# Cross-attention with a routed expert layer: loads of the prologue reordered, twelve buffers for the expert blocks, tail reordered

## What was changed

It is made in seven places.

- The two masks come in one array and one transfer. The output bias is loaded to three rows instead of all 128, behind the others; the value bias has a semaphore of its own. SyncE waits for Wv before it loads batches 2 to 7, and ScalarE issues Wv, the other contexts and Wo only when the first context has landed, with a small exponential ahead of that wait. ScalarE copies the turned x before it makes the mask table.
- GpSimd splits one pair of experts in each of eight iterations, instead of two pairs in each of the first two and one in the next four.
- The rows and the experts of the blocks are loaded to registers four at a time, on SyncE and TensorE.
- Twelve block buffers instead of eight: the four new ones lie in the query tiles and, for results, in the tiles of Wq and Wk; their first use waits for the last scores.
- The block arithmetic has one operation less, a triangular matrix with the diagonal in place of a sum and an addition. In the last iteration it stands behind the normalisation.
- For the second group its part for the experts stands two blocks behind its part for the rows.
- GpSimd's second store stands behind the last reciprocal root.

```diff
...
-def xattn_moe_kernel(nc, x, ctx_in, attn_mask, key_mask, Wq, Wk, Wv, Wo, bq_bk, bv, bo,
+def xattn_moe_kernel(nc, x, ctx_in, masks_in, Wq, Wk, Wv, Wo, bq_bk, bv, bo,
...
     B, T, D = x.shape
-    S = key_mask.shape[0] - 8
+    S = ctx_in.shape[3]
...
     EP = E // 2
-    HR = 8
+    HR = 12
+    HS = 8
...
         eb = sb("eb", [E, D])
-        am8 = sb("am8", [P, T], U8)
-        kp8 = sb("kp8", [P, B], U8)
+        am8 = sb("am8", [P, T + B], U8)
...
         trin = sb("trin", [P, E, E])
-        sbk = sb("sbk", [P, E])
...
         bef = sb("bef", [P, NBP[0]])
-        be = sb("be", [P, NB], I32)
-        ra = sb("ra", [P, NB], I32)
-        hb = sb("hb", [P, HR, CW])
-        ob = e_nat[:, 0:HR, :]
+        be = sb("be", [P, 2, 20], I32)
+        ra = sb("ra", [P, 2, 20], I32)
+        hb = sb("hb", [P, HS, CW])
+        q_flat = [q[:, :, :, :].rearrange("p a k t -> p (a k t)").bitcast(F32) for q in (qH, qL)]
+        wqk = [w_nat[:, n, k, :] for n in range(2) for k in range(KC)]
+        HB = [hb[:, i, :] for i in range(HS)] + [q[:, n * CW:(n + 1) * CW] for q in q_flat for n in range(2)]
+        OB = [e_nat[:, i, :] for i in range(HS)] + wqk
...
-        for n in ("d_w0 d_w1 d_w2 d_w3 d_e d_bqk d_mk d_bias d_z0 d_z1 d_c0 d_c1 d_sc0 d_sc1 d_ebs d_ebp "
+        for n in ("d_w0 d_w1 d_w2 d_w3 d_e d_bqk d_mk d_bv d_bias d_z0 d_z1 d_c0 d_c1 d_sc0 d_sc1 d_ebs d_ebp "
...
             sp.dma_start(bqk[:, :, :], bq_bk).then_inc(s("d_bqk"), 16)
-            sp.dma_start(am8[:, :], attn_mask).then_inc(s("d_mk"), 16)
-            sp.dma_start(kp8[:, :], key_mask).then_inc(s("d_mk"), 16)
+            sp.dma_start(am8[:, :], masks_in).then_inc(s("d_mk"), 16)
             load(1)
-            sp.dma_start(bv_b[:, :], bv.partition_broadcast(P)).then_inc(s("d_bias"), 16)
-            sp.dma_start(bo_b[:, :], bo.partition_broadcast(P)).then_inc(s("d_bias"), 16)
+            sp.dma_start(bv_b[:, :], bv.partition_broadcast(P)).then_inc(s("d_bv"), 16)
...
             sp.dma_start(r_nat[:, :, :], router_w.rearrange("(k p) e -> p k e", p=P)).then_inc(s("d_bias"), 16)
+            for n in range(3):
+                sp.dma_start(bo_b[32 * n:32 * n + 1, :], bo.rearrange("(o d) -> o d", o=1)).then_inc(s("d_bias"), 16)
+            sp.wait_ge(s("d_w2"), 16)
...
+            rows = {}
+
             def load_block(j):
-                p = int(j >= NBP[0])
+                p, n = (1, j - NBP[0]) if j >= NBP[0] else (0, j)
+                if n % 4 == 0:
+                    some = range(n, min(n + 4, NBP[p]))
+                    _, values = nc.values_load_multi_w_load_instructions(
+                        ra[0:1, p, some.start:some.stop], (mybir.EngineType.SP,), min_val=0, max_val=E * CAPR - P)
+                    rows.update(zip(some, values))
...
                     sp.wait_ge(s(f"d_o{j % HR}"), 16 * (j // HR))
-                row = sp.value_load(ra[0:1, j:j + 1], min_val=0, max_val=E * CAPR - P)
-                sp.dma_start(hb[:, j % HR, :], rows_d[p][bass.ds(row, P), :]).then_inc(s(f"d_hb{j % HR}"), 16)
+                elif j == HS:
+                    sp.wait_ge(s("p_st"), 2 * NP * B)
+                sp.dma_start(HB[j % HR], rows_d[p][bass.ds(rows[n], P), :]).then_inc(s(f"d_hb{j % HR}"), 16)
...
                                    base=0, pattern=[[1, P]], channel_multiplier=-1).then_inc(n, 1)
-                pool.affine_select(out=tri8[:, :, :], in_=tri8[:, :, :], compare_op=ALU.is_gt, fill=0.0,
+                pool.affine_select(out=tri8[:, :, :], in_=tri8[:, :, :], compare_op=ALU.is_ge, fill=0.0,
...
                 n = s("g_bo")
-                pool.wait_ge(s("d_bias"), 16 * 5)
+                pool.wait_ge(s("d_bias"), 16 * 6)
...
                 pool.indirect_dma_start(out_rows, bass.IndirectOffsetOnAxis(
-                    ap=hb[:, j % HR, C_ID:C_ID + 1].bitcast(U32), axis=0), ob[:, j % HR, :], None,
+                    ap=HB[j % HR][:, C_ID:C_ID + 1].bitcast(U32), axis=0), OB[j % HR], None,
...
                     output_bias()
-                for n in {-1: [0, 1], 0: [2, 3], 1: [4], 2: [5], 3: [6], 4: [7]}.get(i, []):
+                for n in [i + 1] if i + 1 < KC * EP else []:
...
             store_block(0)
-            store_block(1)
             rsqrt2(B - 1)
-            for j in range(2, 6):
+            for j in range(1, 6):
...
                 if b == 0:
-                    pe.wait_ge(s("d_bias"), 16 * 5)
+                    pe.wait_ge(s("d_bias"), 16 * 6)
...
                 if j < NB:
-                    if j in (0, NBP[0]):
-                        pe.wait_ge(s("v_be"), 2 * phase_of_block(j) + 2)
-                    experts[j] = pe.value_load(be[0:1, j:j + 1], min_val=0, max_val=E - 1)
+                    p = phase_of_block(j)
+                    n = j - NBP[0] * p
+                    if n == 0:
+                        pe.wait_ge(s("v_be"), 2 * p + 2)
+                    if n % 4 == 0:
+                        some = range(n, min(n + 4, NBP[p]))
+                        _, values = nc.values_load_multi_w_load_instructions(
+                            be[0:1, p, some.start:some.stop], (mybir.EngineType.PE,), min_val=0, max_val=E - 1)
+                        experts.update((NBP[0] * p + a, v) for a, v in zip(some, values))
...
                         t = pe.transpose(TURN[j % 2][:, k * P:(k + 1) * P],
-                                         hb[:, j % HR, C_HN + k * P:C_HN + (k + 1) * P], identf[:, :])
+                                         HB[j % HR][:, C_HN + k * P:C_HN + (k + 1) * P], identf[:, :])
...
             def masks():
-                act.wait_ge(s("d_mk"), 32)
-                act.activation(amf[:, :], am8[:, :], ACT.Copy, scale=-BIG).then_inc(s("a_mk"), 1)
-                act.activation(kpf[:, :], kp8[:, :], ACT.Copy, scale=-BIG).then_inc(s("a_mk"), 1)
+                act.wait_ge(s("d_mk"), 16)
+                act.activation(amf[:, :], am8[:, 0:T], ACT.Copy, scale=-BIG).then_inc(s("a_mk"), 1)
+                act.activation(kpf[:, :], am8[:, T:T + B], ACT.Copy, scale=-BIG).then_inc(s("a_mk"), 1)
...
             def split_expert_bias():
-                act.wait_ge(s("d_bias"), 16 * 5)
+                act.wait_ge(s("d_bias"), 16 * 6)
...
             act.dma_start(w_nat[:, 0, :, :], Wq).then_inc(s("d_w0"), 16)
+            act.wait_ge(s("c_warm"), 1)
+            act.activation(lc[:, 0, 0:1], warm[:, 0:1], ACT.Exp)
+            act.wait_ge(s("d_c0"), 16)
...
             keys_high(0)
+            x_high(0)
             masks()
-            x_high(0)
...
-            def blocks(p):
-                n, j0 = NBP[p], NBP[0] * p
+            def block_rows(p):
+                n = NBP[p]
+                dn, mn, pl = done[:, 0:n, :], mine[:, 0:n, :], place[:, 0:n, :]
...
                     v.wait_ge(s("a_T"), B)
-                dn, mn, pl = done[:, 0:n, :], mine[:, 0:n, :], place[:, 0:n, :]
...
                 link(v.tensor_tensor(trin[:, :, :], tri8[:, :, :], nblk[:, :].unsqueeze(1).to_broadcast([P, E, E]), ALU.mult))
-                link(v.tensor_reduce(sbk[:, :], trin[:, :, :], AX_X, ALU.add))
-                link(v.tensor_tensor(endb[:, :], sbk[:, :], nblk[:, :], ALU.add))
+                link(v.tensor_reduce(endb[:, :], trin[:, :, :], AX_X, ALU.add))
...
                 link(v.tensor_tensor(pl, pl, mn, ALU.mult))
-                v.tensor_reduce(ra[:, j0:j0 + n], pl, AX_X, ALU.max).then_inc(s("v_be"), 1)
-                link(v.tensor_reduce(bef[:, 0:n], dn[:, :, 1:E + 1], AX_X, ALU.add))
-                v.tensor_scalar(be[:, j0:j0 + n], bef[:, 0:n], float(E - 1), None, ALU.min).then_inc(s("v_be"), 1)
+                v.tensor_reduce(ra[:, p, 0:n], pl, AX_X, ALU.max).then_inc(s("v_be"), 1)
+
+            def block_experts(p):
+                n = NBP[p]
+                link(v.tensor_reduce(bef[:, 0:n], done[:, 0:n, 1:E + 1], AX_X, ALU.add))
+                v.tensor_scalar(be[:, p, 0:n], bef[:, 0:n], float(E - 1), None, ALU.min).then_inc(s("v_be"), 1)
...
                     v.wait_ge(s(f"d_o{m % HR}"), 16 * (m // HR))
-                v.scalar_tensor_tensor(out=ob[:, m % HR, :], in0=PROD[m % 2], scalar=hb[:, m % HR, C_GATE:C_GATE + 1],
-                                       in1=hb[:, m % HR, 0:D], op0=ALU.mult, op1=ALU.add).then_inc(s("v_by"), 1)
+                elif m == HS:
+                    v.wait_ge(s("p_st"), 2 * NP * B)
+                v.scalar_tensor_tensor(out=OB[m % HR], in0=PROD[m % 2], scalar=HB[m % HR][:, C_GATE:C_GATE + 1],
+                                       in1=HB[m % HR][:, 0:D], op0=ALU.mult, op1=ALU.add).then_inc(s("v_by"), 1)
...
             ln1_apply(1)
-            v.wait_ge(s("d_bias"), 16 * 5)
+            v.wait_ge(s("d_bv"), 16)
...
                             hidden_offset(R)
-                        if i == B - 1:
-                            blocks(0)
...
                             normalise(C)
+                        if i == B - 1:
+                            block_rows(0)
```

(10 more changed lines are left out.)

## What the kernel has to compute

```python
# x (8, 256, 256), ctx (8, 120, 256); 16 heads of 16; 8 experts of 256 x 256; all f32
def xattn(query, key, value, ...):
    q, k, v = query @ Wq.T + bq, key @ Wk.T + bk, value @ Wv.T + bv      # split into heads
    scores = einsum('bqhd,bkhd->bhqk', q, k) * SCALE
    scores = where(attn_mask, -inf, scores); scores = where(key_padding_mask, -inf, scores)
    return einsum('bhqk,bkhd->bqhd', softmax(scores), v) @ Wo.T + bo
def ffn(x, ...):
    probs = softmax(hs @ router_w + router_b); idx = argmax(probs); gate = probs[idx]
    expert_out = einsum('th,ehd->ted', hs, expert_w) + expert_b
    return gate * expert_out[idx]
x = x + xattn(layernorm(x), ctx, ctx, ...)
x = x + ffn(layernorm(x), ...)
```

## Baseline

| | before |
|---|---|
| median of 3 runs | 237.38 us (236.34 to 240.28) |
| profiled execution's own time | 236.34 us |
| its span in the profile | 234.5 us |
| TensorE matmul busy | 196.2 us, 84% |
| VectorE busy | 151.6 us, 65% |
| ScalarE busy | 110.5 us, 47% |
| GpSimd busy | 84.3 us, 36% |
| mean granted TensorE clock | 0.96 |
| HBM traffic | 14.46 MB read, 12.37 MB written |

### One profiled run, no edit

How to read it: one execution, slowest core, us unless ns; L and a number is a source line. 1 busy time by engine, 2 the same in 40 slices (tenths; PEclk the granted TensorE clock), 3 DMA queues, 4 the chain that set the end, 5 groups by cost and what they waited for, 6 DMA issues and landing times.

```text
span 234.5 us, 5247 instructions
## 1 busy us (share of the span) xinstructions
PE 196.2 (84%) x1712; PEld 140.6 (60%) x1712; DVE 151.6 (65%) x503; ACT 110.5 (47%) x242; POOL 84.3 (36%) x119
## 2 busy tenths in 40 slices
PE   5589895999999999999999898686977968675940
PEld 1367563666686676676676565354867856554940
DVE  4449687688669769769847848836556684453530
ACT  0555764675684775675665553652442111111200
POOL 6180895040140440430400400402345574554452
PEclk9999999999999999999999999999997788999795
DMA  6999102490000110110010010247324865767410
GB/s 202 313 359 373 54 3 63 158 328 1 0 3 0 48 49 0 46 48 0 33 61 3 27 65 0 90 116 222 131 80 122 244 171 154 202 173 218 124 40 0
DMA packets 15446, 25.34 MB, mean 108 GB/s; under 512 B 2843, under 2 KB 7351, under 8 KB 15418
## 3 DMA queue, kind: packets, MB, share of 16 engines
q1 hardware_dynamic: 11980, 16.78, 23.8%
q0 software_dynamic: 2720, 6.32, 7.2%
q10 hardware_dynamic: 720, 1.91, 2.3%
HBM read 14.46 MB, written 12.37 MB: 114 GB/s over the span
## 4 chain that ended last, share of the span: by engine, by line
PE 53%; DVE 22%; DMA 10%; issue 6%; ACT 3%; POOL 2%; SPq 2%; POOLq 1%; ACTq 0%; DVEq 0%
PE ps L432 12%; DVE nm L1044 7%; PE ps L542 5%; PE ps L502 5%; PE ps L498 5%; PE ps L472 4%; PE ps L513 4%; DMA out_dram<-e_nat,hb 4%; PE ps L426 3%; DMA kp<-in_key_mask_dram 3%; DMA hb<-rows_by_expert 3%; PE ps L476 3%; PE ps L607 3%; PE ps L589 2%; ACT pr L733 2%
## 5 line engine op out<-in xcount | busy, mean ns | idle before, releaser
L733 ACT ACTIVATE pr<-ps 120x512 f32<-120x512 f32 x64 | 33.0, 603 | 18.5 <-PE ps L502 18.5
L1044 DVE TENSOR_REDUCE nm<-ps 128x4 bf16<-128x480 f32 x64 | 37.5, 649 | 5.0 <-PE ps L476 5.0
L363 POOL DMA_INDIRECT out_dram<-e_nat,hb x30 | 29.5, 984 | 29.3 <-DVE e_nat L1084 21.7
L726 ACT ACTIVATE bH<-ps 128x256 fp32r<-128x256 f32 x30 | 11.2, 381 | 44.8 <-PE ps L589 35.5
L349 POOL TENSOR_TENSOR rs<-ve,mhalf 128x2 f32<-128x2 f32 x8 | 5.7, 714 | 67.3 <-DVE ve L928 67.3
L1084 DVE SCALAR_TENSOR_TENSOR e_nat<-ps,hb 128x256 f32<-128x256 f32 x30 | 14.3, 481 | 12.0 <-PE ps L607 11.7
L589 PE MATMUL ps<-identf,hb 128*128 128x128 f32 x60 | 13.8, 317 | 9.6 <-DMA hb<-rows_by_expert 5.9
L1077 DVE TENSOR_TENSOR bL<-ps,bH 128x256 fp32r<-128x256 f32 x30 | 12.6, 423 | 13.0 <-ACT bH L726 9.2
L325 POOL TENSOR_TENSOR rs<-ve,mhalf 128x2 f32<-128x2 f32 x8 | 5.6, 704 | 39.8 <-DVE ve L928 39.7
L358 POOL DMA_INDIRECT rows_by_expert<-xr,slot x16 | 16.2, 1014 | 7.4 <-DVE slot L1013 4.1
L606 PE MATMUL ps<-eL,bH 128*128 x60 | 18.9, 314 | 0.0
(11 more groups left out here) (146 smaller groups left out, 441.2 us busy)
## 6 DMA issues: line engine op xcount, KB each, us to landing
hb<-rows_by_expert SPq DMA_DIRECT2D x30, 257.0 KB
rows_by_expert<-zer SPq DMA_DIRECT2D x2, 2056.0 KB, 10.9
xr<-in_x_dram SPq DMA_DIRECT2D x8, 256.0 KB, 6.7
e_nat<-in_expert_w_dram SPq DMA_DIRECT2D x2, 1024.0 KB, 7.2
ctxs<-in_ctx_dram ACTq DMA_DIRECT2D x1, 840.0 KB, 7.0
out_dram<-e_nat,hb POOLq DMA_INDIRECT x30
w_nat<-in_Wk_dram ACTq DMA_DIRECT2D x1, 256.0 KB, 3.6
w_nat<-in_Wq_dram ACTq DMA_DIRECT2D x1, 256.0 KB, 4.5
```

What stands on the lines that cost most here:

```text
L363: pool.indirect_dma_start(out_rows, bass.IndirectOffsetOnAxis(ap=hb[:, j % HR, C_ID:C_ID + 1].bitcast(U32), axis=0), ob[:, j % HR, :], Non ...
L733: act.activation(pr[:, r, :, :], SC[r][0:S, :], ACT.Exp, scale=SCALE).then_inc(s("a_exp"), 1)
L1044: v.tensor_reduce(nm[:, b % 2, h, :, 2 * r:2 * r + 2], SC[r][:, 0:G * S].rearrange("p (c e s) -> p c e s", c=KC, e=2), AX_X, ALU.max, nega ...
```

## Expected

The prediction took waits at three places to bound the kernel: prologue, one wait of the last full iteration, tail of thirty blocks. Savings of 2.5 + 1 + 4.5 + 0.4 = 8.4 us off 237.4 gave 229.0 us, range 225.0 to 233.5.

## On the chip

Change in run time: -4.4%.

| | before | after |
|---|---|---|
| median | 240.07 us (236.34 to 243.16, 12 runs) | 227.78 us (224.86 to 229.57, 12 runs) |
| ratio | | 0.956, 95% interval 0.951 to 0.962 |
| span of the profiled execution | 234.5 us | 225.7 us |

The kernel became 4.4% faster; the two profiled executions are 8.8 us apart. The ratio leaves out runs over 1.5% above the fastest of the same kernel in their set, so that it stands for 10.4 us (means of 237.8 and 227.5), where the medians of all runs are 12.3 us apart.

The account below looks back on a forecast made before the run.

Parts of the forecast that it names:

- ring of twelve: Tail of thirty blocks: loads no longer wait for a store into the freed slot; 4.5 us saved, after a discount.
- The prologue: Start of the kernel: xT is copied first and the activation table load hides behind the loads; 2.5 us saved.
- The arithmetic of the blocks moved behind the normalisation: Last full iteration: most of a 2.10 us TensorE wait before the turns at 152.93 goes; 1 us saved.
- The expert splits: Danger in iterations that had no splits before: they hold up GpSimd's rsqrt; no separate size given.
- Four registers per load: Register loads for the blocks: some tenths saved, 0.4 us in the sum.
- The way to the other side: Later Wv, contexts and expert halves stall the first two iterations, rsqrt waits, full DMA queues cancel extra buffers: near 239 us.

## Looking back

### Why the prediction was right, and where it was not

The change took the kernel from 240.07 to 227.78 us (ratio 0.956, interval 0.951 to 0.962), and the prediction said 229.0 in a range of 225.0 to 233.5, with 8.4 us saved. The total was right, and in part by luck: more than half of the sum, 4.5 us for a ring of twelve block buffers instead of eight, was put down to an edit that gives about 1 us, and a gain of 2.4 us that the sum left out filled much of the gap.

The main cause of the gain is the order of small pieces of work on GpSimd, ScalarE and VectorE. Four such pieces stood ahead of something that TensorE's next stage needed, and together they account for 5.3 to 5.5 us of the 8.8 between the two profiled executions: 2.4 us for one store on GpSimd, 1.5 to 1.7 for the block arithmetic, 0.8 for the expert splits and 0.6 for the prologue, which gives 1.9 us when TensorE's clock rises as early as it did in the trace before. Each of the four was put back alone, and its stage became longer again. The totals of these runs resolve the prologue at best; for the other three they show no loss clear of the noise. Of the rest, 2.0 us lie between the last scatter and the turns of block 29, the last of the thirteen last blocks (30.9 us before, 28.9 and 29.0 in two profiles of the changed kernel), and go with the grouped register loads and the ring; 0.9 us lie behind those turns, where two profiles of the very same kernel are 2 us apart; the last 0.4 us or so, between the scatters, were traced to nothing.

- The prologue (ScalarE copies the turned x before it makes the mask table, with fewer and later loads), predicted at 2.5 us: the mechanism was right. With the prologue alone put back the kernel took 230.8 us, 2.2 to 3.0 more than the changed one's 228.59 and 227.78 of other sets, and the query matmuls started at 11.02 us instead of 9.17. What the prediction did not see is that TensorE's clock in the first microseconds is another from execution to execution. In the trace before, four warm-up matmuls took 1.03 us from 6.99; in the first trace after, the same four took 1.91 us from 7.86, that is one matmul of 512 columns every 0.43 us instead of every 0.21, 1.2 GHz instead of 2.4, and the turns behind them came 1.7 us late. The Trainium skill, TensorE: Matmul & The Clock Gate, says in its part on the clock gate that the same kernel runs a different number of its first matmuls at the low clock from run to run; the profiles here agree (until 4.4 us in one, until 10.4 us in another, with the same TensorE program).
- The arithmetic of the blocks moved behind the normalisation, predicted at 1 us: right in place, a little small. Put back alone, it lengthened the last batch's stage from 5.6 to 7.1 us, with a TensorE wait of 1.94 us where the changed kernel has 0.42.
- The ring of twelve, 4.5 us and the largest term: this step failed. The prediction read in the chain that a load waited for a store into its slot and took that loop for what paced the blocks; without it, it expected a block every 1.4 us instead of every 1.85. (It read rounds of 1.6 to 2.8 us in these blocks; the trace before has 1.05 to 2.8 us, 1.83 on average.) With eight buffers in the changed kernel the time was 229.18 us against 228.59 in the same set, ratios of 0.9606 and 0.9605. The waits for stores come back (one store of 2.90 us in the chain) and the last thirteen blocks take 20.3 to 20.5 instead of 19.8 us, which is a block every 1.65 us with twelve buffers. What shortened these blocks from 22.0 us was in the main another edit, the grouped register loads: with twelve buffers but single loads they take 21.4 us in the kernel before and 21.6 in the changed one. Why the slots gave so little was not tested. The chain suggests several limits of nearly the same size: the round from TensorE over ScalarE and VectorE back to TensorE, and GpSimd, which issues stores that are ready 1.28 us apart. DMA was busy at 0.59 to 0.65 of its engines whatever the ring. In the kernel before, the ring alone measured 237.74 against 242.35 us, but runs of before reach down to 234.21 us beside it and to 236.34 in another set, so that this total shows no gain; its last stage was 2.0 us shorter, of which 1.2 us up to the turns of the last block.
- What was left out of the sum: GpSimd's second store ahead of the last reciprocal root, for which the last batch's way to its scatter waits. The prediction did not mention it, though the chain of the trace before runs through it: the variances were ready at 170.2 us, the store waited for VectorE until 171.84, and the root started at 172.83. That line alone put back cost 2.4 us between the scatters (27.5 instead of 25.1 us). Its total, 230.75 us by the median with runs from 227.07 to 231.37, does not resolve this. By the stages it is the largest single part of the gain.
- The expert splits, named by the prediction only as a danger: spread out, they helped. Put back, they made the first maxima of batch 1 come 0.8 us later, which is also what iteration 0 gained (16.8 to 16.1 us); the total (229.73 us, runs from 227.9 to 231.58) does not resolve it. A VectorE operation on 128x2 took 1.26 us beside GpSimd's subtraction of 1.28 us, and 0.17 us without it. The Trainium skill, SBUF — State Buffer, section "SBUF: two separate sides", says that VectorE, in its two-port modes or with two inputs in SBUF, and GpSimd share a pair of ports as an exclusive lock, held for a whole instruction; the trace agrees in that the small operation ended only with the large one (31.56 and 31.54 us), and does not show in which mode it ran.
- Four registers per load, "some tenths": about right, as the difference of two larger terms. With single loads the kernel took 228.41 us (changed 227.78 and 228.59). The thirteen last blocks took 21.6 us instead of 19.8, but the first of them came at 8.0 instead of 9.2 us behind the last scatter, because SyncE works off four registers (3.0 us) before it issues the first load.

The way to the other side that the prediction named, late Wv and contexts or held up roots that stall the first iterations, did not show: iteration 0 became shorter, and the six iterations behind it took 105.2 us in both.

What stays open: how much of the 0.9 us behind the turns of the last block is the change's at all; what the shorter block arithmetic and its split in two parts for the second group give, since neither was put back alone; and what holds VectorE and ScalarE for 3.6 to 4.0 us near the block 14 in profiles of the changed kernel with twelve and with eight buffers. The profile gives that wait to "another core or an unknown queue", and no experiment was made on it.

### What to carry to other kernels

A chain that names a wait for a buffer does not say that the buffer sets the pace: look whether the next limits (here the round through three engines and a store every 1.28 us) are of nearly the same size before a deeper ring gets the largest term. Where an engine off the critical path works through a fixed order, look for the smallest operation that the chain needs (a root on 128x2) and for what stands ahead of it in that order; moving one line was worth more than four buffers. And a change that groups work (four registers per load) is to be counted twice, as what it saves in the steady state and what it puts ahead of the first element.

### What the runs showed of the hardware

TensorE's program in the first 5 us is the same in all kernels, and yet its clock rose anywhere between 4.3 and 10.6 us in eleven profiles, worth 1.5 us in the first scores of the same kernel (23.95 and 25.45 us). It also fell in iteration 0 in five of them, where TensorE waits for VectorE, and the stage then took 17.6 to 19.5 us instead of 16.1 to 16.8. The profile's windows give a granted clock of 1.00 for the first 9 us of the trace in which the matmuls ran at half speed, but its first clock record starts only at 10.5 us; ahead of the first record the durations have to be read instead. A VectorE operation on 128x2 took 1.23 to 1.26 us in three profiles beside a GpSimd subtraction of 128x512, and 0.17 us without one.
